# Moving most of an adjacency matrix's transposes from TensorE to the DMA engines, in a graph-convolution and mixture-of-experts kernel

### What does this kernel compute?

```python
x, adj                                   # float32 (2048, 256), (2048, 2048)
def _graph_conv(feats, adj, W, b):
    agg = adj @ feats
    cat = jnp.concatenate([feats, agg], axis=-1)
    return jax.nn.relu(jnp.einsum('nd,df->nf', cat, W) + b)
h = _graph_conv(_layernorm(x), adj, W1, b1)
x = x + relu(_graph_conv(h, adj, W2, b2) + h)
logits = _layernorm(x) @ Wg              # then top 2 of 8 experts, softmax of the two
x = x + sum_over_the_two(weight * ((silu(x_n @ W1[e]) * (x_n @ W3[e] + b3[e])) @ W2[e]))
```

### What does the change do?

Chunk 0 stays as it was. For the 12 row blocks of chunks 1 to 3, the float32 rows are loaded into two buffers in turn; ScalarE and VectorE write the high and the low half of a whole row block (128 x 2048, float16) into SBUF, and SyncE issues one transposing DMA from SBUF to SBUF for each half into `adj_t`: 24 of them, 512 KB each, on the queue that loads the rows. TensorE has no transposes of these chunks left and waits, at the start of a chunk's adj matmuls, until all of the chunk's transposing DMAs have landed (`row_moved`). The halves have two buffers as well: ScalarE overwrites one when both DMAs out of it have landed.

```diff
+    ROWS = (NC - 1) * TPC
...
+        rows_in = [rb[:, 0:N], rb[:, N:2 * N]]
+        row_halves = [big[:, 2 * N * i:2 * N * (i + 1)].rearrange("p (h n) -> p h n", h=2) for i in range(2)]
...
-            for r in range(TPC):
-                sp.wait_ge(adj_tp, GPC - TPC + (r + 1))
-                sp.dma_start(adj_rows[r], adj[(TPC + r) * P:(TPC + r + 1) * P, :]).then_inc(row_arrived[r], 16)
-            with sp.Fori(2, NC) as c:
-                for r in range(TPC):
-                    sp.wait_ge(adj_tp, (c - 1) * GPC + (r + 1) * GPR)
-                    sp.dma_start(adj_rows[r], adj[bass.ds((c * TPC + r) * P, P), :]
-                                 ).then_inc(row_arrived[r], 16)
+            def load_rows(b):
+                sp.dma_start(rows_in[b % 2], adj[(TPC + b) * P:(TPC + b + 1) * P, :]
+                             ).then_inc(row_arrived[2 + b % 2], 16)
+            def move_rows(b):
+                c, r = 1 + b // TPC, b % TPC
+                for h, done in ((HI, row_hi), (LO, row_lo)):
+                    sp.wait_ge(done, b + 1)
+                    sp.dma_start_transpose(adj_t[:, c, h, :, r * P:(r + 1) * P], row_halves[b % 2][:, h, :]
+                                           ).then_inc(row_moved[b % 2], 16)
+            for b in range(2):
+                sp.wait_ge(adj_tp, GPC - 1 + b)
+                load_rows(b)
+            for b in range(ROWS):
+                if b == TPC:
+                    sp.wait_ge(gw_ready, 3)
+                move_rows(b)
+                if b + 2 < ROWS:
+                    load_rows(b + 2)
...
-            pool.wait_ge(adj_tp, NC * GPC)
+            pool.wait_ge(row_lo, ROWS)
...
@@ TensorE, chunk() @@
...
                 if layer == 0 and not first:
-                    pe.wait_ge(adj_lo, c * GPC + GPC)
+                    for i in range(2):
+                        pe.wait_ge(row_moved[i], c * (16 * TPC))
...
@@ TensorE, the order of the chunks @@
...
-            def with_next(c):
-                return {(i // NT, i % NT): [lambda g=i // 2: transpose_group(c + 1, g, False)]
-                        for i in range(0, KD * NT, 2)}
+            start_order(lambda c: None, x_chunk, lambda n: rows_times_w(0, n), transpose_group)
             beside = {(0, j): [] for j in range(GPC - AHEAD - 2)}
             for g in range(AHEAD, GPC):
                 j = max(g - AHEAD - 2, (g - AHEAD) // 2)
-                beside[(0, j)].append(lambda g=g: transpose_group(0, g, True))
-            beside.update({(1, j): [lambda g=j: transpose_group(1, g, False)] for j in range(GPC)})
+                beside[(0, j)].append(lambda g=g: transpose_group(g))
             chunk(0, 0, True, beside)
             with pe.Fori(1, NC - 1) as c:
-                chunk(0, c, False, with_next(c))
+                chunk(0, c, False, {})
...
@@ ScalarE @@
...
-            def block_high(c, g, first=False):
-                r, jq = block_of(g, first)
-                act.wait_ge(adj_tp, c * GPC + (g + 1))
-                high(adj_t[:, bass.ds(c, 1), HI, JB * jq:JB * (jq + 1), r * P:(r + 1) * P].rearrange(
-                         "p a j w -> p (a j) w"),
+            def block_high(g):
+                r, jq = block_of(g)
+                act.wait_ge(adj_tp, g + 1)
+                high(adj_t[:, 0, HI, JB * jq:JB * (jq + 1), r * P:(r + 1) * P],
                      psum[:, TP[g % 4], :].rearrange("p (j w) -> p j w", j=JB), S_W).then_inc(adj_hi, 1)
+            def rows_high(c, r):
+                i, nth = r % 2, c * (TPC // 2) + r // 2
+                act.wait_ge(row_arrived[2 + i], 16 * nth + 32)
+                if isinstance(c, int) and c == 0 and r < 2:
+                    act.wait_ge(adj_tp, GPC - TPC + r + 1)
+                else:
+                    act.wait_ge(row_moved[i], 32 * nth)
+                high(row_halves[i][:, HI, :], rows_in[i], S_W).then_inc(row_hi, 1)
...
             def layer_1(c, first, more):
                 for f in range(KD):
                     if more:
-                        for g in range(f * GPC // 2, (f + 1) * GPC // 2):
-                            block_high(c + 1, g)
+                        for r in range(f * TPC // 2, (f + 1) * TPC // 2):
+                            rows_high(c, r)
                     relu_1(c, f, first)
...
-            relu_1(0, 0, True)
-            for g in range(GPC):
-                block_high(1, g)
-            relu_1(0, 1, True)
+            layer_1(0, True, True)
...
-            act.wait_ge(adj_tp, NC * GPC)
+            act.wait_ge(row_lo, ROWS)
+            for i in range(2):
+                act.wait_ge(row_moved[i], 16 * ROWS)
...
@@ VectorE @@
...
+            def rows_low(c, r):
+                dve.wait_ge(row_hi, c * TPC + r + 1)
+                low(row_halves[r % 2][:, LO, :], rows_in[r % 2], S_W, row_halves[r % 2][:, HI, :]).then_inc(row_lo, 1)
...
             def layer_1(c, more):
                 for f in range(KD):
                     if more:
-                        for g in range(f * GPC // 2, (f + 1) * GPC // 2):
-                            block_low(c + 1, g)
+                        for r in range(f * TPC // 2, (f + 1) * TPC // 2):
+                            rows_low(c, r)
                     h_split(c, f)
...
-            h_split(0, 0)
-            for g in range(GPC):
-                block_low(1, g)
-            h_split(0, 1)
+            layer_1(0, True)
```

More of the change, by code:

```diff
@@ L60, in moe_gnn_kernel @@
     GPC = TPC * NT // JB
-    GPR = GPC // TPC
+    ROWS = (NC - 1) * TPC
     NP = 3
@@ L269, in moe_gnn_kernel @@
         adj_tp, adj_hi, adj_lo = sem("adj_tp"), sem("adj_hi"), sem("adj_lo")
+        row_hi, row_lo = sem("row_hi"), sem("row_lo")
+        row_moved = [sem(f"row_moved{i}") for i in range(2)]
         sum_mm, sum_read, h_parts, o_ready = sem("sum_mm"), sem("sum_read"), sem("h_parts"), sem("o_ready")
@@ L340, in moe_gnn_kernel, with block_of @@
         AHEAD = NT // 2 - 4
-        def block_of(g, first):
-            return (g % TPC, g // TPC) if first else (g // GPR, g % GPR)
+        def block_of(g):
+            return g % TPC, g // TPC
         def start_order(normalize, transposed, times_w, block_0):
@@ L572, in rows_times_w, with transpose_group @@
                 last.then_inc(u_mm, 1)
-            def transpose_group(c, g, first):
-                r, jq = block_of(g, first)
+            def transpose_group(g):
+                r, jq = block_of(g)
                 if jq == 0:
-                    pe.wait_ge(row_arrived[r], 16 * c + 16)
-                if first and g < 4:
+                    pe.wait_ge(row_arrived[r], 16)
+                if g < 4:
                     pe.wait_ge(xt_lo, KD * NC - 4 + g + 1)
                 else:
-                    pe.wait_ge(adj_lo, c * GPC + (g - 3))
+                    pe.wait_ge(adj_lo, g - 3)
                 for b in range(JB):
@@ L618, in chunk @@
                             work()
-            start_order(lambda c: None, x_chunk, lambda n: rows_times_w(0, n), lambda g: transpose_group(0, g, True))
-            def with_next(c):
-                return {(i // NT, i % NT): [lambda g=i // 2: transpose_group(c + 1, g, False)]
-                        for i in range(0, KD * NT, 2)}
+            start_order(lambda c: None, x_chunk, lambda n: rows_times_w(0, n), transpose_group)
             beside = {(0, j): [] for j in range(GPC - AHEAD - 2)}
@@ L849, in u_high @@
                      S_ACT / S_SUM).then_inc(u_hi, 1)
-            def block_high(c, g, first=False):
-                r, jq = block_of(g, first)
-                act.wait_ge(adj_tp, c * GPC + (g + 1))
-                high(adj_t[:, bass.ds(c, 1), HI, JB * jq:JB * (jq + 1), r * P:(r + 1) * P].rearrange(
-                         "p a j w -> p (a j) w"),
-                     psum[:, TP[g % 4], :].rearrange("p (j w) -> p j w", j=JB), S_W).then_inc(adj_hi, 1)
+            def block_high(g):
+                r, jq = block_of(g)
+                act.wait_ge(adj_tp, g + 1)
+                high(adj_t[:, 0, HI, JB * jq:JB * (jq + 1), r * P:(r + 1) * P],
+                     psum[:, TP[g % 4], :].rearrange("p (j w) -> p j w", j=JB), S_W).then_inc(adj_hi, 1)
+            def rows_high(c, r):
[6 more added lines that the diff above has]
+                high(row_halves[i][:, HI, :], rows_in[i], S_W).then_inc(row_hi, 1)
             def relu_1(c, f, first):
@@ L864, in relu_1 @@
                                      bias=bias_h[:, f:f + 1]).then_inc(sum_read, 1)
-            start_order(normalize, x_high_1, lambda n: u_high(0, n), lambda g: block_high(0, g, True))
+            start_order(normalize, x_high_1, lambda n: u_high(0, n), block_high)
             def layer_1(c, first, more):
@@ L870, in layer_1 @@
                     if more:
-                        for g in range(f * GPC // 2, (f + 1) * GPC // 2):
-                            block_high(c + 1, g)
+                        for r in range(f * TPC // 2, (f + 1) * TPC // 2):
+                            rows_high(c, r)
```

(27 more changed lines are left out.)

### What does the profiler show before the change?

The page is one execution under the profiler, slowest core; times in us unless marked ns, Lnnn a source line. Parts: engine busy times, 40 slices in busy tenths (PEclk is TensorE's granted clock), DMA queues, the critical chain, the costliest instruction groups (busy, mean ns, idle before and its releaser), DMA issues.

```text
span 590.9 us, 11143 instructions
## 1 busy us (share of the span) xinstructions
PE 541.3 (92%) x3255; PEld 333.8 (56%) x3256; DVE 322.1 (55%) x753; ACT 211.2 (36%) x398; POOL 116.3 (20%) x107
## 2 busy tenths in 40 slices
PE   2999999999999999997448999999999999999991
PEld 2776665654654545453314666666666666666660
DVE  5865543440342685776844555565555655556550
ACT  3654433330230636454542233322333223332230
POOL 3600000000000050506350222222222222222221
PEclk9999999999999999998568999999999999999996
DMA  8508634000220675868574444344443344434315
GB/s 305 195 1 328 241 132 153 0 1 0 81 90 11 233 228 178 263 205 309 159 216 117 111 97 97 91 96 108 96 98 90 97 106 98 98 89 98 80 19 160
DMA packets 41271, 76.43 MB, mean 129 GB/s; under 512 B 4608, under 2 KB 29056, under 8 KB 39168
## 3 DMA queue, kind: packets, MB, share of 16 engines
q1 hardware_dynamic: 26912, 59.96, 30.6%
q0 software_dynamic: 7152, 9.34, 9.6%
q10 hardware_dynamic: 7184, 6.83, 3.8%
HBM read 63.49 MB, written 14.72 MB: 132 GB/s over the span
## 4 chain that ended last, share of the span: by engine, by line
PE 83%; POOL 5%; DVE 3%; DMA 3%; issue 2%; ACT 1%; ACTq 1%; POOLq 0%; SPq 0%; DVEq 0%
PE psum L742 26%; PE psum L612 25%; PE psum L770 13%; PE psum L587 5%; POOL routed_rows L508 5%; PE psum L754 4%; PE psum L602 3%; PE psum L569 3%; DMA routed_rows<-rb 2%; PE psum L724 1%; PE psum L671 1%; DVE tu L999 1%; PE psum L660 1%; DMA row_sums<-rb,fixed 1%; ACT tu L815 0%
## 5 line engine op out<-in xcount | busy, mean ns | idle before, releaser
L612 PE MATMUL psum<-big,tu 128*128 128x512 f16 (+1 forms) x768 | 178.4, 379 | 0.1
L742 PE MATMUL psum<-big,tu 128*128 x702 | 165.9, 382 | 2.2 <-DVE tu L999 2.2
L612 PEld LDWEIGHTS psum<-big,tu 128*128 128x128 f16 x768 | 74.8, 98 | 75.5 <-DVE big L999 0.6
L742 PEld LDWEIGHTS psum<-big,tu 128*128 128x128 f16 x702 | 69.0, 99 | 70.1 <-issue 5.3
L533 POOL DMA_INDIRECT row_sums<-rb,fixed x39 | 60.9, 1561 | 214.3 <-DVE rb L1257 214.3
L770 PE MATMUL psum<-big,rb 128*128 x702 | 83.0, 273 | 1.4 <-DVE rb L1251 1.4
L1251 DVE TENSOR_TENSOR rb<-psum,rb 128x512 f16<-128x512 f32 x78 | 39.9, 553 | 72.0 <-ACT rb L815 72.0
L815 ACT ACTIVATE rb<-psum 128x512 f16<-128x512 f32 x78 | 34.0, 487 | 125.3 <-PE psum L754 125.3
L770 PEld LDWEIGHTS psum<-big,rb 128*128 128x128 f16 x702 | 68.6, 98 | 9.3 <-issue 1.6
L999 DVE SCALAR_TENSOR_TENSOR big<-psum,big 128x512 f16<-128x512 f32 (+1 forms) x64 | 44.0, 690 | 45.5 <-ACT big L815 45.5
L1234 DVE SCALAR_TENSOR_TENSOR rb<-psum,tu 128x512 f32<-128x512 f32 x78 | 43.6, 559 | 34.5 <-ACT rb L969 34.5
(11 more groups left out here) (121 smaller groups left out, 413.8 us busy)
## 6 DMA issues: line engine op xcount, KB each, us to landing
tu<-in_L_ffn_b_dram SPq DMA_DIRECT2D x39, 384.0 KB, 3.3
stage<-in_L_ffn_W_dram SPq DMA_DIRECT2D x26, 384.0 KB, 3.7
big<-in_adj_dram SPq DMA_DIRECT2D x8, 1024.0 KB, 4.9
rb<-in_adj_dram SPq DMA_DIRECT2D x8, 1024.0 KB, 6.2
tu<-in_L_ffn_W_dram SPq DMA_DIRECT2D x17, 384.0 KB, 4.5
gw<-routed_rows SPq DMA_DIRECT2D x39, 129.0 KB, 2.0
big<-in_x_dram SPq DMA_DIRECT2D x4, 512.0 KB, 5.9
rb<-in_x_dram ACTq DMA_DIRECT2D x4, 512.0 KB, 3.8
```

What stands on the lines that cost most here:

```text
L612: last = mm(psum[:, SUM[f], :], u[:, a, j, f * P:(f + 1) * P], adj_t[:, bass.ds(c, 1), b, j, :].rearrange("p a w -> p (a w)"), start=False ...
L742: last = mm(psum[:, m, :], x_part[:, a, k * P:(k + 1) * P], w, start=(n == 0), stop=(n == 3 * KD - 1))
```

### How fast was the old version?

| | |
|---|---|
| device time, median of 3 | 593.02 us (592.1 to 594.83) |
| span of the profiled execution | 590.9 us |
| TensorE matmul busy | 541.3 us, 92% |
| VectorE busy | 322.1 us, 55% |
| ScalarE busy | 211.2 us, 36% |
| TensorE's share of the chain of waits | 83% |
| TensorE from 38 to 170 us | busy in 131.3 of 132 us |
| DMA busy share, 78 to 110 us and 110 to 142 us | 0.37 and 0.00 |

### Did it help?

Run time went up by 3.7%.

The changed kernel takes 614.5 us (median of 4, 612.5 to 617.4) against 593.5 us (592.1 to 594.8): ratio 1.037, 95% interval 1.034 to 1.040. It is slower by 21 us. The span of its profiled execution is 610.7 us, 19.8 us more than before.

The account below looks back on a forecast made before the run. The prediction took 24 transposing DMAs in one queue, 5.5 us each, to bound chunk 3's start: 593 + 53 = 646 us, less a little for the split's overlap, 640 us. Range: 578 us to DMAs of about 10 us, 161 us late.

Parts of the forecast that it names:

- TensorE's order sets the time, and 48 groups of 0.44 us, 21 us, are taken from it: Between adj matmul steps on never-resting TensorE: removing 48 groups of four transposes, 0.44 us each, takes 21 us off the path.
- The first transposing DMA starts near 53 us: Start of the new path: chunk 0 transposed by about 48 us, then a block's split, so first DMA near 53 us.
- The splits: Splitting a 2048-column block: 2.2 us on ScalarE, 2.5 us on VectorE, shorter than two transposing DMAs, so not binding.
- 24 DMAs have to pass at 3.3 us each, beside the loads, to keep chunk 3's start: Before chunk 3's adj matmuls: keeping their 132.2 us start needs 24 DMAs in 79 us, 3.3 us each, beside the loads.
- A transposing DMA takes 5.5 us: In the DMA queue: 5.5 us per 512 KB transposing DMA, an estimate between bounds; 24 end at 185 us.
- 53 us of a delay: At chunk 3's start: 24 DMAs ending at 185 us make it begin 53 us later than before.
- 107 ns: DMA engines' price for a 2.2 KB packet from the earlier queue row, also applied to 256-byte packets.
- the bound by bytes (1.6 us): Lower price bound for a transposing DMA: 512 KB at the queue's earlier rate by bytes take 1.6 us.
- the one by packets (14 us): Upper price bound for a transposing DMA: 2048 packets of 256 bytes over 16 engines at 107 ns take 14 us.
- Nothing behind chunk 3 gives the delay back: After chunk 3: layer 2 keeps its order, so the whole 53 us delay reaches the end.
- At under 2.5 us for a DMA chunk 1 starts some 6 us late and 15 us are gained: Strongest opposite case: DMAs near the rate by bytes, TensorE binds from chunk 2, 21 - 6 = 15 us gained, 578 us.

### Why the prediction had the direction and twice the size

The main cause of the loss is the rate at which the DMA engines deliver transposed row blocks. The change takes 48 groups of transposes out of TensorE's order, but makes chunks 1 to 3 wait for twelve row blocks, each a load of 1 MB and two transposing DMAs of 512 KB on the same 16 DMA engines. Such a block passed every 8.3 us, the DMA share between 1.00 and 1.12, where TensorE would use one in 5.8 us. With the later loads left out, two transposing DMAs passed in 5.1 us and the kernel took 587.6 us, less than the 592.2 us of the kernel before on the same chip.

The start of the adj matmuls of each chunk, in us from the start of the span:

| kernel | chunk 1 | chunk 2 | chunk 3 | device time |
|---|---|---|---|---|
| before | 71.4 | 101.9 | 132.2 | 593.5 |
| no transposes, loads or waits of chunks 1 to 3 | 64.3 | 87.6 | 110.9 | 570.4 |
| changed | 85.8 | 120.4 | 150.9 | 614.5 |
| changed, later loads left out | 75.6 | 103.4 | 128.3 | 587.6 |
| changed, loads issued by ScalarE | 88.1 | 123.7 | 150.9 | 609.9 |
| changed, plain DMAs, 256-byte runs | 84.3 | 115.5 | 143.2 | 604.7 |
| changed, plain DMAs, 4 KB runs | 78.7 | 107.6 | 132.6 | 595.5 |

Against the kernel with no transposes, chunk 1 of the changed one starts 21.5 us late, chunk 2 32.8 and chunk 3 40.0 us late. Half of the price thus falls before chunk 1: its first transposing DMA is issued at 52.6 us, when the two row buffers have been freed, loaded and split, and eight DMAs with their loads take until 85.8 us. The other half is the rate afterwards.

Point by point:

- *TensorE's order sets the time, and 48 groups of 0.44 us, 21 us, are taken from it.* Right: with only this part of the change the kernel took 570.4 us against 592.2, 22 us less.
- *The first transposing DMA starts near 53 us.* Right: 52.6 us. The splits were taken as 2.2 and 2.5 us and took 1.9 and 2.3 us.
- *24 DMAs have to pass at 3.3 us each, beside the loads, to keep chunk 3's start.* The form was right. They needed 98 us from 52.6 to 150.9 us, 4.1 us each, loads included.
- *A transposing DMA takes 5.5 us.* This is the step that failed: it took 4.1 us with its share of the loads and at most 2.6 us without them. It made 53 us of a delay that was 18.8 us at chunk 3. The count of packets was right (2,048 expected, 2,080 found). The price was not: 107 ns was that of packets of 2.2 KB. From the queue's rows, the added packets cost (0.427 x 610.7 - 0.306 x 590.9) x 16 / 49,920 = 26 ns each, and by the run without the later loads at most 2.6 us x 16 / 2,080 = 20 ns. Without other traffic such a DMA passes in 2.6 us, 200 GB/s, nearer to the bound by bytes (1.6 us) than to the one by packets (14 us).
- *Nothing behind chunk 3 gives the delay back.* Right within 1.5 us: chunk 3 ended 21.3 us later, the span 19.8 us.
- *At under 2.5 us for a DMA chunk 1 starts some 6 us late and 15 us are gained.* Not reached. The 6 us hold for 2.2 us a DMA; at 2.5 us the same sum, 53 + 8 x 2.5 = 73 us against 64.3 us without transposes, gives nearly 9 us. At 2.6 us a DMA without loads 4.6 us were gained; the loads of 1 MB, which the kernel needs as well, add 3.2 us a block (8.3 less 5.1). The sum named the loads but gave them no engine time of their own.
- *Left out: the clock.* Three chunks were entered after idle time, at a granted clock of 0.50 in the window before chunk 1, and took 23.4, 23.2 and 23.2 us for 96 matmuls in place of 20.9 us at 1.00: some 7.2 us. Only chunk 3's part is a loss of its own, as chunks 2 and 3 waited for their transposing DMAs in any case: 18.8 us of later start and 2.5 us of slower clock are the 21.3 us by which chunk 3 ended later.

The account of TensorE agrees: 33.8 us of idle time, 7.2 us of slower adj matmuls and 1.3 us in the six matmuls ahead of chunk 1 (2.7 us in place of 1.4) came, 21.1 us of transposes went, together 21.2 us.

What was not the cause: SyncE's issue time looked like it, as SyncE was occupied with hardly a gap and the chain of waits gives its transposing DMAs 12% of the span. But plain DMAs cut the median issue from 2.9 to 0.7 us and the kernel still took 604.7 us. Nor was it the loads' place in the queue: issued by ScalarE they came earlier and a block still took 8.1 us. That run's 609.9 us (ratio 1.028, interval 1.024 to 1.032, against 1.037, interval 1.034 to 1.040) shows that some 5 us hang on the order. In the profiled executions chunk 3 began at 150.9 us in both and the spans differ by 2.1 us, which is chunk 3's faster clock (20.9 us in place of 23.2); where the rest lies is not shown. The Trainium skill (DMA: Bandwidth & Descriptors, Rules for kernel authors) says that spreading DMAs over issuing engines brings no bandwidth, as they all run on the same 16 engines; these traces agree, with 8.1 us a block against 8.3.

What makes the moves dear is in good part the size of the pieces. With plain DMAs, 256-byte runs gave 260 GB/s and 604.7 us, 4 KB runs 339 GB/s and 595.5 us; the transposition itself accounts for some 9 us: the changed kernel took 21.1 us more than the kernel before (614.5 against 593.5), with plain DMAs it took 12.5 us more (604.7, a single execution, against 592.2). The Trainium skill (DMA: Bandwidth & Descriptors, Why small descriptors are slow (HBM only)) limits the penalty of small packets to transfers with HBM; here SBUF to SBUF moves in small packets, beside loads from HBM, cost the kernel 9 us more than in long ones, and for this mixture the measurement decides. How much of it is the moves' own and how much the loads' beside them stays open. What a third row buffer would give was not tried.

### What carries over to other kernels?

Work that is taken off the busiest engine has to fit, in rate and in start time, where it goes. Compare the time in which the consumer uses a unit (5.8 us for a row block here) with the time in which the new path delivers one with all its traffic on it (8.3 us: 5.1 for two transposing DMAs without the load, 3.2 more with it), and ask when the first unit can be there. When an issuing queue seems to be the bottleneck, look at the DMA share of the same windows: here it was at 1.00 and above, and the long issues were for the most part back-pressure and not the limit.

### What did the runs show of the hardware?

- A transposing DMA of 128 x 2048 float16 from SBUF to SBUF went out in 2,080 packets of 252 bytes on average, passed every 2.6 us when there was no other traffic (SyncE issuing without a break, so the engines may be faster) and landed 4.7 us after its issue (5.0 us beside the loads).
- It held SyncE's queue for 1.9 us at the least, and at the median for 2.3 us without the later loads and 2.9 us beside them; a plain DMA of the same size and runs for 0.6 and 0.7 us.
- The same 512 KB as plain 256-byte runs were hardly cheaper: a row block 7.7 us against 8.7 us in the same stretch; in 4 KB runs it took 6.9 us.
- TensorE's granted clock was 1.00 from 57 to 66 us and 0.50 from 75 to 84 us, with idle stretches of 12.1 and 8.3 us around it; the next 96 adj matmuls took 23.4 us where they take 20.9 us at 1.00.
